# Router from two-part f16 operands, and a new order of divisions, turned rows and heads in a two-layer decoder

## The chip, the cores and the metric

The kernel runs as one program on the 8 cores of a Trainium2 chip. Every core computes 128 of the 1,024 output rows. The metric is the time on the device of the slowest core, in microseconds (us). On a core, PE is the engine for matrix products, DVE the vector engine, ACT the scalar engine (ScalarE), POOL GpSimd, SP the engine that starts most of the transfers. Each engine works through its own list of instructions in order; engines wait for each other by semaphores.

## What is computed

A decoder of two layers on x (2 x 512 x 128) with a context of 2 x 77 x 128. Each of the six blocks adds to x what it makes from the normalised x. Cut to the blocks that the change touches:

```python
# layer 0, cross attention: 16 heads of 8, keys and values from the context
att = softmax(einsum('bxhd,byhd->bhxy', q, k) * scale)
x = x + einsum('bhxy,byhd->bxhd', att, v).reshape(B, SQ, H) @ Wout.T + bout
# layer 0, experts: 8 experts, the two best of each row
logits = einsum('nh,eh->ne', xt, router_w)
scores, expert_idx = top_k(softmax(logits), 2)
h = einsum('nh,ehd->end', xt, up_proj)
hidden = silu(h[..., :D]) * h[..., D:]
out = einsum('ne,enh->nh', gate, einsum('end,edh->enh', hidden, down_proj))
# layer 1, cross attention: 8 heads of 64, keys from x and latents
attn = softmax(einsum('bhid,bhjd->bhij', q, k))
out = einsum('bhij,bhjd->bhid', attn, v) ... @ Wout
```

Ahead of them stands a decaying attention (layer 0), between them a gated attention with a moving average (layer 1), and behind them a feed-forward block with ternary weights.

## The kernel before

Everything is written out by hand: each engine has one list, and the order in the lists is the order of the code. Rows are kept in eight tiles of 128 (`X[:, t, :]`, `NT` = 8, `TB` = 4 tiles of each of the two sequences). PSUM is one tile `banks` of eight banks, `B(i)`, and the numbers of banks in use are written out.

**Layer 0, cross attention.** The eight tiles are taken as four halves (`HALF` = 4, two tiles each, h = 0 to 3). For each half PE makes scores for the maxima (line 879), turns the negative maxima (`turn_neg`, line 900), makes the scores again in three chunks of keys (`products0`, line 918), adds the maxima (`less_max`, line 931), and multiplies the exponentials with the values (`values0`, line 948, three rounds). ACT makes the exponentials (line 551). DVE takes the maxima (line 1383), divides (`divide0`, lines 1403 and 1404, one division of 128 x 128 for each of the two tiles), PE makes the output product (`out0`, line 957), DVE adds it to X (`add_out0`, line 1459), takes mean and variance (`variances2`), POOL the root (line 369), DVE normalises (`normal2`, line 1425) and PE turns the normalised rows (`turn2`, line 969). The turned rows are split in two f16 parts: ACT writes the higher part (`high2`, line 559), DVE the lower one (`low2`, line 1431), both into `xhl`; ACT copies the turned rows in fp32 too (`copy2`, line 564, into `xT`), for the router alone.

Even halves use bank 6 for values and output product, odd ones bank 7 (`HALF_BANK`); the turned maxima of the odd halves use bank 6 as well (`NEG_BANK`). So `turn_neg(3)` waits until DVE has added the first half's output, and so do the values of the third half:

```python
if h == 3:
    pe.wait_ge(x_done, NB + 1)      # turn_neg
if c == 0 and h >= 2:
    pe.wait_ge(x_done, NB + h - 1)  # values0
```

**Experts.** For each of the two sequences (b) and each of the eight experts, n = 0 to 15: PE makes `ups(n)` (line 1005: two outputs, each from three f16 products high x high, high x low, low x high), ACT the silu (line 622), DVE the hidden product (line 1500), PE `downs(n)` (line 1020), ACT weighs by the gate (line 633), DVE adds (line 1508). The router (`router(b)`, line 975) stands behind `ups(0)` for the first sequence and behind `downs(5)` for the second. DVE reads its logits (`read_logits`, line 1468, `lg_read`) and chooses. The first router writes bank 3, which is also a bank of `ups(2)`, so `ups(2)` waits for `lg_read`.

**Layer 1, cross attention.** Eight heads, h = 0 to 7, on PE: `scores1(h)` (line 1210) into one of three pairs of banks, `turn_p(h)` (lines 1217 and 1218: the scaled weights turned), `values1(h)` (line 1228, bank 6), `out1(h)` (line 1233). DVE takes the maximum (line 1741), scales (line 1747) and copies the values out of bank 6 (`copy_o`, line 1757); ACT makes the exponential (line 745) and copies the turned weights (line 752). `values1(h)` waits for `copy_o(h-1)`.

Of the kernel before, what the change touches and what calls it, by code (L numbers as in the profile page):

```python
# [105 lines left out]
def program(nc, a, out):  # L106
    ctx = ExitStack()
    with ctx:
        def sb(name, shape, dt=F32):
            return ctx.enter_context(nc.sbuf_tensor(name, shape, dt))  # L110
# [7 lines left out]
        def B(i):  # L118
            return banks[:, i, :]
# [53 lines left out]

        xhl = sb("xhl", [P, 2, NT * P], F16)
        uphl = sb("uphl", [P, 2, NE, 2 * FE], F16)
        qk0 = sb("qk0", [P, 3])
        lam = sb("lam", [P, 1])
        decay = sb("decay", [P, SEQ])
# [97 lines left out]
        ker_ready, bias_added = sem("ker_ready"), sem("bias_added")  # L276
        x_high, x_low = sem("x_high"), sem("x_low")
        up_high, up_low = sem("up_high"), sem("up_low")
        rot_ready = sem("rot_ready")
        wsum_ready = sem("wsum_ready")  # L280
        wtern = sem("wtern")
# [10 lines left out]
        ind_ready, neg_empty, neg_ready, negT_ready, negT_copied = [sem(n) for n in ("ind_ready", "neg_empty", "neg_ready", "negT_ready", "negT_copied")]  # L292
        st_ready, e_out, v_round, o_used, x2_ready = sem("st_ready"), sem("e_out"), sem("v_round"), sem("o_used"), sem("x2_ready")
        var2, rstd2, shift2, z2_ready, zT2_ready = sem("var2"), sem("rstd2"), sem("shift2"), sem("z2_ready"), sem("zT2_ready")
        x2_high, x2_low, xT2_copied = sem("x2_high"), sem("x2_low"), sem("xT2_copied")
        x_biased = sem("x_biased")
        x_done = sem("x_done")
        decay_set = sem("decay_set")
# [170 lines left out]
        def _(act):  # L469
# [88 lines left out]
                part = PARTS2[h]  # L558
                act.activation(xhl[:, 0, part], B(TURN2_BANK[h])[:, 0:part.stop - part.start], ACT.Copy, scale=X_UP).then_inc(x2_high, 1)

            def copy2(h):
                act.wait_ge(x2_low, h + 1)
                part = PARTS2[h]
                act.activation(xT[:, part], B(TURN2_BANK[h])[:, 0:part.stop - part.start], ACT.Copy).then_inc(xT2_copied, 1)

            def normal2(h):

                act.wait_ge(shift2, h - 1)
# [17 lines left out]
            for h in range(HALF):  # L586
                copy_negT(h)
                if h == 0:
                    high_q(1)
                    expert_weights(0)  # L590
                if h == 1:
                    expert_weights(1)
                exp0(h, 0, 0)
                exp0(h, 0, 1)
                if h == 3:
                    high2(0)
                exp0(h, 2, 0)
                exp0(h, 2, 1)
                if h == 1:
                    magnitudes()  # L600
            copy2(0)
            high2(1)
            copy2(1)

            def second_weight(b):

# [43 lines left out]
            for n in range(2 * NE):  # L650
                silu(n)
                if n == 1:
                    second_weight(0)
                if n == 4:
                    normal2(2)
                    normal2(3)
                if n >= 2:
                    weigh(n - 2)
                if n == 5:
                    high2(2)  # L660
                if n == 6:
                    copy2(2)
                if n == 8:
                    second_weight(1)
                if n == 10:
                    rest_out()
                if n == NE + 5:
                    turn(0)
# [104 lines left out]
        def _(pe):  # L773
# [196 lines left out]
                ins.then_inc(zT2_ready, 1)  # L970

            def router(b):
                pe.wait_ge(xT2_copied, b + 2)
                for t in range(TB * b, TB * b + TB):
                    ins = mm(B(LG_BANK[b])[:, NE * (t % TB):NE * (t % TB) + NE], xT[:, P * t:P * t + P], w_mid[:, M_RT:M_RT + NE], start=True, stop=True)
                ins.then_inc(lg_ready, 1)

            def rest():
# [9 lines left out]
            def ups(n):  # L988
                b, e = n // NE, n % NE
                if n == 0:  # L990
                    pe.wait_ge(up_low, 4)
                    pe.wait_ge(xT2_copied, 1)
                if n == 1:
                    pe.wait_ge(xT2_copied, 2)
# [12 lines left out]
                ins.then_inc(up_ready, 1)  # L1007
# [51 lines left out]
            for h in range(1, HALF):  # L1059
                last = h == HALF - 1  # L1060
                products0(h, 0, (0, 1), None if last else 4 * h + 4)
                turn_neg(h)
                products0(h, 1, (0, 1))
                if not last:
                    scores0(4 * h + 5)
                less_max(h, (0, 1))
                values0(h - 1, 0)
                if last:
                    turn2(0)
                    values0(h - 1, 1)  # L1070
                    out0(h - 2)
                products0(h, 0, (2,), None if last else 4 * h + 6)
                less_max(h, (2,), (0,))
                if not last:
                    values0(h - 1, 1)
                products0(h, 1, (2,), None if last else 4 * h + 7)
                less_max(h, (2,), (1,))
                if h == 2:
                    out0(0)
                values0(h - 1, 2)  # L1080
            values0(HALF - 1, 0)
            turn2(1)
            values0(HALF - 1, 1)
# [136 lines left out]
            def values1(h):  # L1220
                pe.wait_ge(tp_copied, h + 1)
                pe.wait_ge(tc_copied, h + 1)
                if h >= 1:
                    pe.wait_ge(o1_copied, h)
                o = B(6)[:, 0:P]
                for c in range(KCH):
                    rows = P if c < TB else CTX
                    ins = mm(o, kvX[0:rows, c, :], pT1[0:rows, h % 2, c, :], start=(c == 0), stop=(c == TB))  # L1228
                ins.then_inc(pv_ready, 1)
# [6 lines left out]

            scores1(0)
            scores1(1)
            pe.wait_ge(qk_low, 4)
            pe.wait_ge(kv_made, 1)  # L1240
            for h in range(H1):
                turn_p(h)
                if h + 2 < H1:
                    scores1(h + 2)
                if h >= 1:
                    values1(h - 1)
                if h >= 2:
                    out1(h - 2)
# [21 lines left out]
        def _(dve):  # L1270
# [194 lines left out]
            def read_logits(b):  # L1465
                ts = slice(TB * b, TB * b + TB)
                dve.wait_ge(lg_ready, b + 1)
                dve.tensor_copy(lg[:, ts, :], B(LG_BANK[b])[:, 0:TB * NE].rearrange("p (t e) -> p t e", e=NE)).then_inc(lg_read, 1)

            def choose(b):  # L1470

# [47 lines left out]
            for h in range(HALF - 1):  # L1519
                if h == 1:  # L1520
                    low_weights(0, 0)
                    low_weights(0, 1)
                max0(4 * h + 4)
                if h == 0:
                    low_q(1)
                if h == 2:
                    divide0(0, 0)
                max0(4 * h + 5)
                if h == 2:
                    divide0(0, 1)  # L1530
# [12 lines left out]
                negate_max(h + 1)  # L1543
            add_out0(0)
            variances2(0)
            divide0(1, 0)
            normal2(0)
            divide0(1, 1)
            low2(0)
            add_out0(1)  # L1550
            variances2(1)
            normal2(1)
            divide0(2, 0)
            low2(1)
            divide0(2, 1)
            divide0(3, 0)
            divide0(3, 1)
# [196 lines left out]

            def copy_o(h):
                dve.wait_ge(pv_ready, h + 1)
                dve.tensor_copy(oT1[:, h % 2, :], B(6)[:, 0:P]).then_inc(o1_copied, 1)  # L1757

            max1(0)
            max1(1)  # L1760
            scale_p(0)
            for h in range(H1):
                copy_pc(h)
                if h + 1 < H1:
# [108 lines left out]
```

## Time and profile before

| | us |
|---|---|
| median of three runs | 173.63 |
| the profiled execution | 174.39 |
| its span on core 7, the slowest | 172.6 |
| its span on cores 0 to 7 | 170.8, 169.2, 169.4, 172.4, 169.8, 172.4, 169.1, 172.6 |
| busy on core 7: PE, DVE, ACT, POOL | 158.2, 129.2, 96.2, 29.1 |

The profile is of one execution. The span is counted on each core from its first to its last instruction; the execution's own time is longer by what lies around that. Line numbers are those of the kernel before. A row of a timeline holds the start, the time from the first start to the last end, engine, line, operation, output and inputs, shape and count; in brackets stands how long the engine had been idle before and who released it. PE's instructions overlap: the next one starts about 0.16 us before the recorded end of the one ahead.

### The profile page before, as it was taken

How to read it: one execution, taken by the hardware profiler on the slowest of the kernel's cores; microseconds unless marked ns; L12 is line 12 of the kernel's file. 1: busy time of each engine (PE TensorE's matmuls, PEld its weight loads, DVE VectorE, ACT ScalarE, POOL GpSimd, SP SyncE). 2: the span in 40 equal slices, each digit the busy share in tenths (PEclk: the TensorE clock that was granted, in tenths of full speed). 3: DMA queues.
4: the chain of work that ended last, by engine and by line, in shares of the span. 5: the costliest groups of instructions: out<-in, count | busy, mean ns of one | idle time of the engine just before them, and what ended most of it. 6: DMA issues, size and time to landing. Idle time of an engine off the chain costs nothing.

```text
span 172.6 us, 3512 instructions; the slowest of 8 cores (169.1 to 172.6 us)
## 1 busy us (share of the span) xinstructions
PE 158.2 (92%) x1304; PEld 106.0 (61%) x1304; DVE 129.2 (75%) x370; ACT 96.2 (56%) x217; POOL 29.1 (17%) x72
## 2 busy tenths in 40 slices
PE   6979988999999989999899999989997599999982
PEld 2336833535556546777677776547964368899871
DVE  0288768678697778995999998779899957774660
ACT  2159155476762645399786979277663625656021
POOL 3073368760001010030002000500003000000110
PEclk9999999999999999999999999999999969999999
DMA  4619995000000000000000000000000000000000
GB/s 83 186 32 277 287 351 235 2 4 0 0 6 4 0 4 0 0 0 6 0 0 4 0 2 0 0 4 0 2 0 0 0 0 4 0 0 4 0 0 15
DMA packets 1832, 6.52 MB, mean 38 GB/s; under 512 B 331, under 2 KB 664, under 8 KB 1432
## 3 DMA queue, kind: packets, MB, share of 16 engines
q1 hardware_dynamic: 1528, 6.15, 11.3%
q10 hardware_dynamic: 288, 0.16, 0.4%
q8 instruction: 10, 0.16, 0.4%
q14 instruction: 6, 0.05, 0.1%
HBM read 6.24 MB, written 0.07 MB: 37 GB/s over the span
## 4 chain that ended last, share of the span: by engine, by line
PE 62%; DVE 19%; ACT 6%; DMA 4%; issue 4%; POOL 3%; DVEq 0%; ACTq 0%
PE banks L1005 12%; PE banks L1020 9%; PE banks L1228 6%; PE banks L948 4%; DMA X<-in_x 4%; PE banks L918 4%; PE banks L1210 3%; PE banks L1217 3%; PE banks L784 2%; POOL rs L369 2%; PE banks L879 2%; PE banks L1031 2%; PE banks L779 2%; DVE mx L1383 2%; PE banks L794 2%
## 5 line engine op out<-in xcount | busy, mean ns | idle before, releaser
L369 POOL TENSOR_TENSOR rs<-ve,half 128x2 f32<-128x2 f32 (+3 forms) x14 | 12.3, 879 | 127.9 <-DVE ve L1415 34.8
L784 PE MATMUL banks<-dense 128*128 128x512 bf16 (+1 forms) x93 | 25.4, 392 | 1.4 <-POOL dense L359 1.3
L1005 PE MATMUL banks<-xhl,uphl 128*128 128x512 f16 x96 | 23.3, 379 | 0.0
L633 ACT ACTIVATE turned<-banks,gate 128x128 f32<-128x128 f32 x60 | 17.3, 381 | 1.8 <-PE banks L1020 1.3
L1020 PEld LDWEIGHTS banks<-w_dn,hid 128*128 128x128 f32 x128 | 16.5, 191 | 2.8 <-issue 1.2
L1020 PE MATMUL banks<-w_dn,hid 128*128 128x128 f32 x128 | 17.1, 276 | 0.2 <-ACT turned L633 0.2
L1383 DVE TENSOR_REDUCE mx<-banks 128x8 f32<-128x616 f32 x16 | 12.7, 797 | 5.1 <-PE banks L879 4.9
L551 ACT ACTIVATE turned<-banks 103x1024 f32<-103x1024 f32 (+1 forms) x16 | 12.2, 810 | 7.0 <-PE banks L931 7.0
L784 PEld LDWEIGHTS banks<-dense 128*128 128x128 bf16 x93 | 9.3, 110 | 11.0 <-issue 4.2
L1005 PEld LDWEIGHTS banks<-xhl,uphl 128*128 128x128 f16 x96 | 9.3, 100 | 8.1 <-issue 0.4
L1500 DVE SCALAR_TENSOR_TENSOR hid<-banks,queries 128x512 f32<-128x512 f32 x16 | 11.0, 685 | 1.1 <-ACT queries L622 1.1
L622 ACT ACTIVATE queries<-banks 128x512 f32<-128x512 f32 x16 | 9.7, 609 | 3.2 <-PE banks L1005 3.1
L1508 DVE TENSOR_TENSOR X<-turned,X 128x512 f32<-128x512 f32 x15 | 10.3, 686 | 1.3 <-ACT turned L633 1.1
L745 ACT ACTIVATE w_up<-banks,mx 128x589 f32<-128x589 f32 x8 | 6.0, 753 | 9.3 <-DVE mx L1742 9.2
L918 PE MATMUL banks<-xhl,KS 32*103 32x256 f16 (+1 forms) x144 | 10.6, 276 | 0.5 <-DVE mx L1383 0.2
L1228 PE MATMUL banks<-late,kvX 128*128 128x128 f32 (+1 forms) x80 | 10.7, 280 | 0.3 <-DVE oT L1757 0.3
L493 ACT ACTIVATE Z<-X,shift,rs 128x128 f32<-128x128 f32 x16 | 6.6, 482 | 7.2 <-DVE shift L1305 7.2
L918 PEld LDWEIGHTS banks<-xhl,KS 32*103 32x103 f16 (+1 forms) x144 | 6.9, 121 | 5.7 <-ACT turned L551 3.2
L1228 PEld LDWEIGHTS banks<-late,kvX 128*128 128x128 f32 (+1 forms) x80 | 9.6, 191 | 1.0 <-issue 0.4
L1283 DVE BATCH_NORM_STATS2 st<-X 128x6 f32<-128x128 f32 x20 | 4.4, 281 | 7.7 <-DMA X<-in_x 7.6
L879 PE MATMUL banks<-KS,xhl 32*128 32x308 f16 x96 | 8.6, 291 | 0.9 <-DVE xhl L1366 0.6
L1210 PE MATMUL banks<-kvhl,qkhl 128*128 128x512 f16 (+1 forms) x48 | 8.1, 311 | 0.0
(271 smaller groups left out, 316.7 us busy)
## 6 DMA issues: line engine op xcount, KB each, us to landing
bias<-in_rows SPq DMA_DIRECT2D x1, 1152.0 KB, 12.7
w_up<-in_up SPq DMA_DIRECT2D x1, 1024.0 KB, 10.9
w_heads<-in_heads SPq DMA_DIRECT2D x1, 1024.0 KB, 15.4
w_mid<-in_mid SPq DMA_DIRECT2D x1, 676.0 KB, 7.7
X<-in_x SPq DMA_DIRECT2D x2, 256.0 KB, 7.0
w_dn<-in_down SPq DMA_DIRECT2D x1, 512.0 KB, 11.7
w_ffn<-in_ffn SPq DMA_DIRECT2D x1, 512.0 KB, 13.5
early<-in_early SPq DMA_DIRECT2D x1, 487.0 KB, 8.2
```

The lines of the kernel that those rows point to most:

```text
L369: pool.tensor_tensor(o, i, half[0:o.shape[0], 0:o.shape[1]], ALU.pow).then_inc(done, 1)
L551: act.activation(pT0[0:rows, h % 2, c0:c0 + n, 2 * j:2 * j + 2, :].rearrange("p c j q -> p j c q"), banks[0:rows, 2 * j:2 * j + 2, 0:n * H ...
L633: ins = act.activation(weighted[:, n % 2, P * i:P * i + P], B(DOWN_BANK[n % 2])[:, P * i:P * i + P], ACT.Copy, scale=gate[:, t, e:e + 1])
L784: mm(B(o)[:, 0:width], dense[:, 0:P], dense[:, 0:width], start=True, stop=True)
L879: ins = mm(B(at + i)[:, 0:M_COLS], xhl[strip, x, P * t:P * t + P], KS[strip, m, t // TB, :], start=(p == 0), stop=(p == 2))
L918: mm(B(2 * j + i)[0:CH_ROWS[c], HP * k:HP * k + HP], KS[strip, m, h // 2, CH_AT[c]:CH_AT[c] + CH_ROWS[c]], xhl[strip, x, HP * h:HP * h + H ...
L1005: ins = mm(o, uphl[:, w, e, FE * s:FE * s + FE], xhl[:, x, SEQ * b:SEQ * b + SEQ], start=(p == 0), stop=(p == 2))
L1020: ins = mm(B(DOWN_BANK[n % 2])[:, P * i:P * i + P], hid[:, n % 2, P * i:P * i + P], w_dn[:, e, :], start=True, stop=True)
L1210: ins = mm(pair[h % 3][:, k0:k1], qkhl[:, x, h, :], kvhl[:, m, k0:k1], start=(p == 0), stop=(p == 2))
L1228: ins = mm(o, kvX[0:rows, c, :], pT1[0:rows, h % 2, c, :], start=(c == 0), stop=(c == TB))
L1383: dve.tensor_reduce(mx0[:, t // 2 % 2, t % 2, 2 * HPS * j:2 * HPS * (j + 1)].rearrange("p (s h) -> p s h", s=2), banks[:, at:at + 2, 0:M_C ...
L1500: dve.scalar_tensor_tensor(hid[:, n % 2, :], B(VAL_BANK[n % 3]), UP_BACK, sg[:, n % 2, :], ALU.mult, ALU.mult).then_inc(hid_ready, 1)
```

## The change

1. The router takes f16 parts. Its weight (8 columns) is split into `rthl`, the higher part by ACT behind the magnitudes, the lower by DVE. `router(b)` makes three products for each tile from `xhl` and `rthl`, waits for the lower part of the rows (`x2_low`) in place of the fp32 copy, and `read_logits` scales back. The three `copy2` and their semaphore are gone.
2. On DVE both divisions of the second half (`divide0(1, 0)`, `divide0(1, 1)`) come ahead of the first half's output addition, both additions and variances come together, then both normalisations and both lower parts, and then the four last divisions.
3. On PE `turn2(0)` moves out of the last half's loop, behind its last round of the third half's values. On ACT `high2(0)` moves behind the last exponential.
4. In layer 1's cross attention `scores1(2)` comes ahead of the first `turn_p`, and DVE's `scale_p(1)` directly behind `scale_p(0)`.
5. The last head's values go to bank 4 and no longer wait for `copy_o(6)`.

```diff
             def router(b):
-                pe.wait_ge(xT2_copied, b + 2)
+                pe.wait_ge(x2_low, b + 2)
+                if b == 0:
+                    pe.wait_ge(rt_low, 1)
                 for t in range(TB * b, TB * b + TB):
-                    ins = mm(B(LG_BANK[b])[...], xT[:, P * t:P * t + P], w_mid[:, M_RT:M_RT + NE], start=True, stop=True)
+                    for p, (x, w) in enumerate(PASSES):
+                        ins = mm(B(LG_BANK[b])[...], xhl[:, x, P * t:P * t + P], rthl[:, w, :],
+                                 start=(p == 0), stop=(p == 2))
...
                 values0(h - 1, 0)
                 if last:
-                    turn2(0)
                     values0(h - 1, 1)
                     out0(h - 2)
...
                 values0(h - 1, 2)
+            turn2(0)
             values0(HALF - 1, 0)
             turn2(1)
...
+            dve.wait_ge(rt_high, 1)
+            dve.scalar_tensor_tensor(rthl[:, 1, :], ..., ALU.mult, ALU.subtract).then_inc(rt_low, 1)
+            divide0(1, 0)
+            divide0(1, 1)
             add_out0(0)
             variances2(0)
-            divide0(1, 0)
-            normal2(0)
-            divide0(1, 1)
-            low2(0)
             add_out0(1)
             variances2(1)
+            normal2(0)
             normal2(1)
+            low2(0)
+            low2(1)
             divide0(2, 0)
-            low2(1)
             divide0(2, 1)
...
             scores1(0)
             scores1(1)
+            scores1(2)
             pe.wait_ge(qk_low, 4)
...
-                if h + 2 < H1:
+                if 3 <= h + 2 < H1:
                     scores1(h + 2)
...
             def values1(h):
-                if h >= 1:
+                if 1 <= h < H1 - 1:
                     pe.wait_ge(o1_copied, h)
-                o = B(6)[:, 0:P]
+                o = B(4 if h == H1 - 1 else 6)[:, 0:P]
```

DVE's list behind the last maxima, before (`neg` the negative maxima, `rd` and `oT` a division, `X` the output addition, `st`, `mv`, `ve` mean and variance, `Z` the normalised rows):

```order
L1396 SCALAR_TENSOR_TENSOR neg<-mx,neg 128x8x4
L1459 TENSOR_TENSOR X<-banks,X 128x256
L1410 BN_STATS st<-X 128x6 x2
L1413 BN_AGGR mv<-st 128x2 x2
L1415 TENSOR_SCALAR ve<-mv 128x2
L1403 RECIPROCAL rd<-banks 128x128
L1404 TENSOR_TENSOR oT<-banks,rd 128x128
L1425 TENSOR_SCALAR Z<-X,mv,rs 128x128 x2
```

The same place after the change (line numbers of the changed kernel):

```order
L1391 SCALAR_TENSOR_TENSOR neg<-mx,neg 128x8x4
L1541 SCALAR_TENSOR_TENSOR rthl<-w_mid,rthl 128x8
L1398 RECIPROCAL rd<-banks 128x128
L1399 TENSOR_TENSOR oT<-banks,rd 128x128
L1398 RECIPROCAL rd<-banks 128x128
L1399 TENSOR_TENSOR oT<-banks,rd 128x128
L1454 TENSOR_TENSOR X<-banks,X 128x256
```

The addition into X stood directly behind the negative maxima; now the router's lower part and both divisions stand between.

PE's list from the turned maxima of the last half, before (`neg` turned with `identb`; `turned` and `V` or `summer` are a round of values; `con,Z` are the turned rows of a half):

```order
L900 MATMUL banks<-identb,neg 128x128 x2
L918 MATMUL banks<-xhl,KS 103x256 x12
L931 MATMUL banks<-negT,ind 103x256 x8
L948 MATMUL banks<-turned,V 32x256 x4
L948 MATMUL banks<-turned,summer 32x256 x4
L969 MATMUL banks<-con,Z 128x128 x2
L948 MATMUL banks<-turned,V 32x256 x4
L948 MATMUL banks<-turned,summer 32x256 x4
L957 MATMUL banks<-w_mid,oT 128x128 x2
```

After:

```order
L893 MATMUL banks<-identb,neg 128x128 x2
L911 MATMUL banks<-xhl,KS 103x256 x12
L924 MATMUL banks<-negT,ind 103x256 x8
L941 MATMUL banks<-turned,V 32x256 x4
L941 MATMUL banks<-turned,summer 32x256 x4
L941 MATMUL banks<-turned,V 32x256 x4
L941 MATMUL banks<-turned,summer 32x256 x4
L950 MATMUL banks<-w_mid,oT 128x128 x2
```

The turned rows of the first half are gone from between the two rounds of values; the output product of the second half (`w_mid,oT`) still stands behind both rounds, and all of it behind the turned maxima.

## Rows read from the trace of the kernel before

**Rows 1.** Cores: span and mean granted TensorE clock, cores 0 and 7.

```profile
core 0: 170.8 us, clock 0.999
core 7: 172.6 us, clock 0.990
```

**Rows 2.** Timeline of PE, core 7, 53 to 69 us (columns as told above).

```profile
53.69 0.61 PE L948 MATMUL banks<-turned,summer 102*32 102x256 f32 x8
...
55.02 0.28 PE L900 MATMUL banks<-identb,neg 128*128 128x128 bf16 x2
...
56.25 0.64 PE L948 MATMUL banks<-turned,V 103*32 103x256 f32 x8
...
58.62 0.71 PE L957 MATMUL banks<-w_mid,oT 128*128 128x128 f32 x4
...
62.34 0.44 PE L969 MATMUL banks<-con,Z 128*128 128x128 f32 x2 [0.55 <-DVE Z L1425]
...
64.57 1.47 PE L1005 MATMUL banks<-xhl,uphl 128*128 128x512 f16 x6
...
68.42 1.46 PE L1005 MATMUL banks<-xhl,uphl 128*128 128x512 f16 x6
```

**Rows 3.** Timeline of DVE, core 7, 53 to 68 us.

```profile
53.80 0.42 DVE L1459 TENSOR_TENSOR X<-banks,X 128x256 f32<-128x256 f32 x1
...
61.68 0.60 DVE L1425 TENSOR_SCALAR Z<-X,mv,rs 128x128 f32<-128x128 f32 x2 [0.82 <-POOL rs L369]
...
63.39 0.41 DVE L1431 SCALAR_TENSOR_TENSOR xhl<-banks,xhl 128x256 f16<-128x256 f32 x1
...
66.11 0.95 DVE L1403 RECIPROCAL rd<-banks 128x128 f32<-128x128 f32 x1
...
67.29 0.68 DVE L1500 SCALAR_TENSOR_TENSOR hid<-banks,queries 128x512 f32<-128x512 f32 x1
67.89 0.18 DVE L1468 COPY lg<-banks 128x32 f32<-128x32 f32 x1
```

**Rows 4.** Chain that ended last, core 7: start, length, engine and line.

```profile
57.32 0.37 PE banks L969 x2
```

**Rows 5.** Groups by line: count | busy us, mean ns of one | idle before.

```profile
L1005 PEld LDWEIGHTS banks<-xhl,uphl 128*128 128x128 f16 x96 | 9.3, 100 | 8.1 <-issue 0.4
...
L975 PEld LDWEIGHTS banks<-w_mid,queries 128*128 128x128 f32 x16 | 2.0, 191 | 0.8 <-ACT queries L564 0.7
```

**Rows 6.** Timeline of PE, core 7, around the second router.

```profile
81.53 1.05 PE L1020 MATMUL banks<-w_dn,hid 128*128 128x128 f32 x8
83.10 1.06 PE L975 MATMUL banks<-w_mid,queries 128*128 128x8 f32 x8 [0.51 <-ACT queries L564]
84.01 1.46 PE L1005 MATMUL banks<-xhl,uphl 128*128 128x512 f16 x6
```

**Rows 7.** Timeline of PE, core 7, layer 1's cross attention.

```profile
131.40 0.30 PE L1183 MATMUL banks<-con,kvX 128*128 128x128 f32 x1 [1.05 <-DVE kvX L1704]
...
134.61 1.68 PE L1210 MATMUL banks<-kvhl,qkhl 128*128 128x512 f16 x12
138.31 0.88 PE L1217 MATMUL banks<-con,w_up 128*128 128x128 f32 x4 [2.02 <-DVE w_up L1747]
...
146.53 0.60 PE L1217 MATMUL banks<-con,w_up 128*128 128x128 f32 x4
...
158.88 1.35 PE L1228 MATMUL banks<-late,kvX 128*128 128x128 f32 x10 [0.25 <-DVE oT L1757]
```

**Rows 8.** Timeline of PE, core 0, first and fourth turned weights.

```profile
137.71 0.63 PE L1217 MATMUL banks<-con,w_up 128*128 128x128 f32 x4 [2.02 <-DVE w_up L1747]
...
144.74 0.60 PE L1217 MATMUL banks<-con,w_up 128*128 128x128 f32 x4
```

**Rows 9.** Stretch of core 7: length, busy us of PE, PEld, DVE, ACT, POOL, granted clock, DMA.

```profile
138.30:142.00 3.70, 3.69 (x17) 2.67 (x18) 1.81 (x5) 0.70 (x2) 0.00 (x0) 0.54 0.00 0
```

**Rows 10.** Groups by line, as in rows 5.

```profile
L1741 DVE TENSOR_REDUCE mx<-banks 128x1 f32<-128x589 f32 x8 | 6.1, 764 | 0.6 <-PE banks L1210 0.6
```

More of the change, by code:

```diff
@@ L175, in program @@
         uphl = sb("uphl", [P, 2, NE, 2 * FE], F16)
+        rthl = sb("rthl", [P, 2, NE], F16)
         qk0 = sb("qk0", [P, 3])
@@ L278, in program @@
         up_high, up_low = sem("up_high"), sem("up_low")
+        rt_high, rt_low = sem("rt_high"), sem("rt_low")
         rot_ready = sem("rot_ready")
@@ L294, in program @@
         var2, rstd2, shift2, z2_ready, zT2_ready = sem("var2"), sem("rstd2"), sem("shift2"), sem("z2_ready"), sem("zT2_ready")
-        x2_high, x2_low, xT2_copied = sem("x2_high"), sem("x2_low"), sem("xT2_copied")
+        x2_high, x2_low = sem("x2_high"), sem("x2_low")
         x_biased = sem("x_biased")
@@ L559, in high2 @@
                 act.activation(xhl[:, 0, part], B(TURN2_BANK[h])[:, 0:part.stop - part.start], ACT.Copy, scale=X_UP).then_inc(x2_high, 1)
[L561 to L564, printed above, removed]
             def normal2(h):
@@ L594, in _ @@
                 exp0(h, 0, 1)
-                if h == 3:
-                    high2(0)
                 exp0(h, 2, 0)
@@ L600, in _ @@
                     magnitudes()
-            copy2(0)
+                    act.activation(rthl[:, 0, :], w_mid[:, M_RT:M_RT + NE], ACT.Copy, scale=W_UP).then_inc(rt_high, 1)
+            high2(0)
             high2(1)
-            copy2(1)
             def second_weight(b):
@@ L660, in _ @@
                     high2(2)
-                if n == 6:
-                    copy2(2)
                 if n == 8:
@@ L972, in router @@
             def router(b):
-                pe.wait_ge(xT2_copied, b + 2)
+                pe.wait_ge(x2_low, b + 2)
+                if b == 0:
+                    pe.wait_ge(rt_low, 1)
                 for t in range(TB * b, TB * b + TB):
-                    ins = mm(B(LG_BANK[b])[:, NE * (t % TB):NE * (t % TB) + NE], xT[:, P * t:P * t + P], w_mid[:, M_RT:M_RT + NE], start=True, stop=True)
+                    for p, (x, w) in enumerate(PASSES):
+                        ins = mm(B(LG_BANK[b])[:, NE * (t % TB):NE * (t % TB) + NE], xhl[:, x, P * t:P * t + P], rthl[:, w, :],
+                                 start=(p == 0), stop=(p == 2))
                 ins.then_inc(lg_ready, 1)
@@ L991, in ups @@
                     pe.wait_ge(up_low, 4)
-                    pe.wait_ge(xT2_copied, 1)
-                if n == 1:
-                    pe.wait_ge(xT2_copied, 2)
                 if n == 2:
@@ L1467, in read_logits @@
                 dve.wait_ge(lg_ready, b + 1)
-                dve.tensor_copy(lg[:, ts, :], B(LG_BANK[b])[:, 0:TB * NE].rearrange("p (t e) -> p t e", e=NE)).then_inc(lg_read, 1)
+                dve.tensor_scalar(lg[:, ts, :], B(LG_BANK[b])[:, 0:TB * NE].rearrange("p (t e) -> p t e", e=NE), UP_BACK, None,
+                                  ALU.mult).then_inc(lg_read, 1)
             def choose(b):
@@ L1543, in _ @@
                 negate_max(h + 1)
+            dve.wait_ge(rt_high, 1)
+            dve.scalar_tensor_tensor(rthl[:, 1, :], w_mid[:, M_RT:M_RT + NE], W_UP, rthl[:, 0, :], ALU.mult, ALU.subtract).then_inc(rt_low, 1)
+            divide0(1, 0)
+            divide0(1, 1)
             add_out0(0)
             variances2(0)
-            divide0(1, 0)
-            normal2(0)
-            divide0(1, 1)
-            low2(0)
             add_out0(1)
             variances2(1)
+            normal2(0)
             normal2(1)
+            low2(0)
+            low2(1)
             divide0(2, 0)
-            low2(1)
             divide0(2, 1)
@@ L1756, in copy_o @@
                 dve.wait_ge(pv_ready, h + 1)
-                dve.tensor_copy(oT1[:, h % 2, :], B(6)[:, 0:P]).then_inc(o1_copied, 1)
+                dve.tensor_copy(oT1[:, h % 2, :], B(4 if h == H1 - 1 else 6)[:, 0:P]).then_inc(o1_copied, 1)
             max1(0)
@@ L1761, in _ @@
             scale_p(0)
+            scale_p(1)
             for h in range(H1):
                 copy_pc(h)
-                if h + 1 < H1:
+                if 2 <= h + 1 < H1:
                     scale_p(h + 1)
```

## Prediction, made before the changed kernel ran

> **What bounds the kernel now.** I read the cores first. The two rows shown are a core that kept its clock and the slowest one [rows 1]: mean granted clock 0.999 against 0.990. Three cores (3, 5, 7) read 0.990 and are the three slowest. The profiled execution took 174.39 us, 1.79 us more than core 7's span; the median of the three runs shown is 173.63, or 0.76 us less. I make the sum in the profiled execution and take 0.76 off at the end.
>
> Next, the chain that ended last and the timeline of PE on core 7. From 53 to 104 us the chain lies almost wholly on PE, one matmul behind the other; PE stands idle only twice there, 0.55 us at 62.34 [rows 2] and 0.51 us at 83.10 [rows 6]. So in this stretch whatever keeps PE waiting is paid in full. DVE in the same stretch [rows 3] runs just beside PE: what matters is which of its results PE asks for first. In the last attention PE is again the bound, except for one gap of 2.02 us before the first turned weights [rows 7].
>
> **The change, part by part.**
>
> *Divisions of the second half first.* In the old order DVE adds the first half's output (line 1459) at 53.80 and is done at 54.22 [rows 3]. PE's turned maxima of the last half (line 900) start at 55.02 [rows 2] and wait for nothing, although `turn_neg(3)` asks for that addition (`x_done`, bank 6). In the new order two divisions stand ahead of it. The first needs the last values of the second half, whose matmuls end at 53.69 + 0.61 = 54.30 [rows 2]. So: 54.4 for the start, 1.18 us for each division (66.11 to 67.29 [rows 3]), 0.42 for the addition: 54.4 + 2.36 + 0.42 = 57.2. PE holds at 55.02 until about 57.25, a new wait of 2.2 us. PE takes instructions in order, so everything of the last half stands behind it.
>
> What is late next: the product that DVE's second addition reads (line 957) ended 4.31 us after the turned maxima (59.33 against 55.02 [rows 2]). Without the turned rows moved out of this stretch (0.37 [rows 4]) that is 3.94, so 61.2. From that product to the point where DVE could normalise took 61.68 - 0.82 - 59.33 = 1.53 us [rows 2, 3], so 62.7, and two normalised tiles take 0.60: 63.3. PE gets to the turned rows (`turn2(0)`, now behind the scores and the third chunk) sooner: old 55.02 to 61.79 (62.34 less its idle 0.55) less 0.37 and less one round of values, about 1.0 (half of 56.25 to 58.62 less 0.37 [rows 2]), is 5.4, so 62.65. A wait of 0.7 us replaces the old one of 0.55. Then turned rows 0.37, values about 0.9, and 62.34 to 64.57 = 2.23 as before [rows 2]: the first expert starts at about 66.9 instead of 64.57, **2.3 us late**.
>
> DVE now does both lower parts ahead of the four last divisions. The second ended 63.39 + 0.41 = 63.80, 1.02 us after its turned rows (62.34 + 0.44) [rows 2, 3]. New: those end near 65.1, so 66.1. Four divisions of 1.18 make 70.8; the hidden product takes 0.60 to the next start (67.29 to 67.89), and reading the logits 0.18 [rows 3]: 71.5. The third expert (`ups(2)`) waits for just that read (`lg_read`), and PE is there at 66.9 + 3.85 (64.57 to 68.42 [rows 2]) = 70.75. So another 0.8: the third expert starts at 71.5 instead of 68.42, **+3.1**. The expert loop behind it is bound by PE, so that stays.
>
> *Router from f16 parts.* Four fp32 matmuls become twelve f16 ones, and ScalarE's three fp32 copies (line 564) go. The first router's length doesn't count: PE waits 0.8 right behind it. The second waited 0.51 for such a copy; with the part of the preceding matmul that would have overlapped (0.16) that is 0.67, and the lower part that replaces it as condition is there before, since the copy itself waited for it (`copy2`, `x2_low`). Its own length was 84.01 - 83.10 = 0.91 [rows 6] for 8 passes, 0.114 each, with weight loads of 191 ns; f16 loads show 100 ns [rows 5]. At the same overlap a pass is 0.06 us, twelve 0.72: 0.2 less. Bounds: no overlap at all, 1.2; twice the overlap, 0.36. I take 0.72, since it follows the nearest row: **-0.87** (-0.4 to -1.2). The two small instructions that make the weight's parts run under waits (DVE idles from about 54 to 54.4 for its first division; ScalarE does its one behind the magnitudes, a head and a half ahead): 0, or 0.2 each, a small instruction's length as for the logits, if the cover went.
>
> The Trainium skill ("TensorE: Matmul & The Clock Gate", section "LDWEIGHTS (loading the stationary operand)") counts a weight load as its columns over 1.2 GHz whatever the type, which makes, as an estimate from that page, 107 ns for 128 columns and 1.28 us for twelve. By it the second router would lose 0.37 instead of winning 0.2, and the sum would be 0.6 higher. The rows do not speak for it, as fp32 passes of the same columns come every 0.114 us with loads of 191 ns.
>
> *Third head's scores ahead.* They move into the gap of 2.02 us [rows 7], where PE is free; they need only queries that are ready by then. From the first turned weights to the fourth it takes 144.74 - 137.71 = 7.03 us on core 0 [rows 8]. Two heads' scores are recorded with 1.68 [rows 7], one so with about 0.8; at most that and a short wait behind it go, 1.0. But the third head's maximum (0.76 [rows 10]), exponential and scaling still come behind the first head's work on DVE and ScalarE, and PE, now sooner at the third turned weights, waits for them: nothing is the lower bound. Between the ends, nearer the upper one, as only one of the chain's links is behind new work, I take **-0.65**.
>
> *Last head's values in another bank.* They no longer wait for the copy of the head before: idle 0.25 at 158.88 [rows 7], with the overlap of 0.16: **-0.42**.
>
> *The clock.* From 138.3 to 142 core 7 got 0.54 of the clock [rows 9], that is mostly the lower level, 1.2 GHz; the gap of 2.02 us stands ahead of it. First to fourth turned weights took 146.53 - 138.31 = 8.22 there against 7.03 on core 0 [rows 7, 8]: 1.19 us for the low clock. All eight cores had that gap, three fell. The gap of 1.05 at 131.40 [rows 7] brought no fall on any. Filled with one head's scores the old gap shrinks to about 1.25, nearer to the second: I take the fall as gone, **-1.19**. The new wait of 2.2 us on PE is like the first, so some cores should fall there: with three in eight, and the four cores of the longest spans (0, 3, 5, 7) deciding the time, one of them falls with about 0.85. Price by the same row, in a stretch where PE is the bound: **+1.3** (0 to 1.85, half of the row's 3.7 us).
>
> Sum: 174.39 + 3.1 - 0.87 - 0.65 - 0.42 - 1.19 + 1.3 = 175.66; less 0.76, **174.9 us** on the scale of the median, +0.7%.
>
> **Rivals.**
> 1. PE keeps its clock through the new wait, on the late cores at least: 174.9 - 1.3 = 173.6, no change at all. For it: five of eight cores kept theirs through 2.02 us.
> 2. The fall in the last attention stays as well, on the core that decides: 176.1. For it: there is still a gap of about 1.25 us, with short ones behind it.
> 3. Slower. The low clock is renewed: the wait of 2.2 us is followed by 0.7 and 0.8 us, and PE stays at the lower level until the expert loop. The stretch from 57 to 71 us would then pay three times 1.2 instead of once, +2.4: 177.3. It is over 2% from about 7 us at the low level on. Against it: the one fall in the rows was over by 142 us [rows 9].
> 4. Faster. The new wait isn't there, if the addition's result isn't what PE holds for at line 900. Then only the savings are left: 173.63 - 0.87 - 0.65 - 0.42 - 1.19 = 170.5, and up to 0.5 less. Against it: the code asks for `x_done` there, and again at the values behind it, and the divisions stand ahead of it on every core.
>
> **How the numbers follow.** Forecast 0.50; rival 1 0.22; rival 2 0.12; rival 3 0.08; rival 4 0.08. The predicted time is the forecast's, 174.9. The range leaves out rivals 3 and 4 and keeps rivals 1 and 2 with the router's and the scores' bounds (about 1.2 down from rival 1, 0.7 up from rival 2): 172.4 to 176.8. A measurement of this kernel can tell about 2%, 3.5 us, from no change: faster than 170.2 needs rival 4 and its last half microsecond, 0.05; slower than 177.1 is rival 3 and a little of rival 2, 0.10; within 2%, 0.85.
>
> **What would show it.** PE's line for the turned maxima of the last half should show about 2.2 us idle with DVE's addition as releaser; the turned rows 0.7, the third expert 0.8 with the logits' read; the second router none. DVE should stand idle some 3 us between the second half's divisions and its second addition. In the last attention the gap should read about 1.25, and the last head's values none. The clock should read half speed for some 3 us behind 57 us on some cores and nowhere in the last attention. The prediction falls if the turned maxima start without a wait, or if DVE's lateness is made good before the third expert.

## The result and the profile after

The changed kernel takes 176.81 us, the median of five runs (176.23 to 177.26), against 173.63 before: a ratio of 1.0185 with an interval of 1.0157 to 1.0214. The forecast was 174.9, the range ended at 176.8. The profiled execution took 176.81 us as well. Line numbers in this section are those of the changed kernel: turned maxima L893, values L941, output product L950, turned rows L962, experts' ups L999, router L971, downs L1014, DVE's addition L1454, its reading of the logits L1463.

The view of the cores of the changed kernel answers to [rows 1]: the span from the first to the last instruction, and the mean granted clock.

```profile
core 0: 172.3 us, clock 0.990
core 1: 170.8 us, clock 1.000
core 2: 171.8 us, clock 0.990
core 3: 174.9 us, clock 0.980
core 4: 171.7 us, clock 0.990
core 5: 174.5 us, clock 0.976
core 6: 171.0 us, clock 1.000
core 7: 172.9 us, clock 0.990
```

Before, three cores read 0.990. Now six lie at 0.990 or below, and two of them, 3 and 5, lost twice as much of the clock as the other four; these two set the time. The same holds in the other four runs: the slowest core there has a mean clock of 0.97 to 0.98. Over the five runs 31 of 40 readings lie at 0.99 or below and 10 of them at 0.98 or below, at least one in every run, and not always on the same cores (3 and 5 here, 6 alone in another run, 3 and 4 in a third). Where the clock went shows in a line of the page, the granted clock in 40 slices of the slowest core, in tenths of full speed:

```profile
PEclk9999999999999579999999999999999999999999
```

All of it is lost in one place, from about 57 to 65 us. The timeline of PE there on core 3 (start, length, engine, line, operation, output and inputs, shape, count, in brackets the idle time ahead and what ended it) answers to [rows 2]:

```profile
53.17 0.61 PE L941 MATMUL banks<-turned,summer 102*32 102x256 f32 x8
...
56.81 0.37 PE L893 MATMUL banks<-identb,neg 128*128 128x128 bf16 x2 [2.23 <-DVE X L1454]
...
62.55 1.15 PE L950 MATMUL banks<-w_mid,oT 128*128 128x128 f32 x4
...
65.80 0.44 PE L962 MATMUL banks<-con,Z 128*128 128x128 f32 x2 [0.50 <-DVE Z L1420]
...
69.40 1.47 PE L999 MATMUL banks<-xhl,uphl 128*128 128x512 f16 x6
70.71 0.45 PE L971 MATMUL banks<-rthl,xhl 128*128 128x8 f16 x12
71.01 1.46 PE L999 MATMUL banks<-xhl,uphl 128*128 128x512 f16 x6
```

The turned maxima, which waited for nothing before, wait 2.23 us for DVE's addition, on all eight cores. DVE's timeline on core 3 shows why, and answers to [rows 3]: two divisions stand ahead of the addition at 56.25.

```profile
53.85 0.96 DVE L1398 RECIPROCAL rd<-banks 128x128 f32<-128x128 f32 x1 [0.41 <-PE banks L941]
...
55.05 0.95 DVE L1398 RECIPROCAL rd<-banks 128x128 f32<-128x128 f32 x1
...
56.25 0.41 DVE L1454 TENSOR_TENSOR X<-banks,X 128x256 f32<-128x256 f32 x1
...
63.80 0.42 DVE L1454 TENSOR_TENSOR X<-banks,X 128x256 f32<-128x256 f32 x1 [6.14 <-PE banks L950]
...
73.75 0.18 DVE L1463 TENSOR_SCALAR lg<-banks 128x32 f32<-128x32 f32 x1
```

PE starts again at 56.81 and runs at half speed, at 1.2 GHz, the lower of the clock's two levels. The stretches of core 3 (length, busy time with count of PE, PEld, DVE, ACT and POOL, granted clock, DMA share, GB/s) answer to [rows 9]:

```profile
53.70:56.80 3.10, 0.88 (x16) 0.63 (x13) 2.84 (x6) 0.00 (x0) 0.00 (x0) 0.98 0.00 0
56.80:63.60 6.80, 6.79 (x58) 3.92 (x58) 0.80 (x5) 2.32 (x3) 0.73 (x1) 0.51 0.00 0
63.60:65.80 2.20, 1.70 (x34) 0.83 (x33) 1.83 (x8) 1.08 (x2) 0.48 (x1) 1.00 0.00 0
```

From the start of the turned maxima to that of the turned rows it takes 8.99 us on core 3 (56.81 to 65.80). Core 1 kept its clock, and core 0 fell less; their timelines of PE give the same two points. Core 1:

```profile
55.81 0.27 PE L893 MATMUL banks<-identb,neg 128*128 128x128 bf16 x2 [2.23 <-DVE X L1454]
...
61.70 0.44 PE L962 MATMUL banks<-con,Z 128*128 128x128 f32 x2 [0.50 <-DVE Z L1420]
...
65.30 1.47 PE L999 MATMUL banks<-xhl,uphl 128*128 128x512 f16 x6
```

Core 0:

```profile
55.68 0.27 PE L893 MATMUL banks<-identb,neg 128*128 128x128 bf16 x2 [2.23 <-DVE X L1454]
...
63.20 0.44 PE L962 MATMUL banks<-con,Z 128*128 128x128 f32 x2 [0.50 <-DVE Z L1420]
```

That is 5.89 without a fall, 7.52 on core 0 (+1.63) and 8.99 on core 3 (+3.10); core 5 takes 8.83 (+2.94). The mean granted clock from 55 to 70 us has the same three levels: 1.00 on cores 1 and 6, 0.89 on cores 0, 2, 4 and 7, 0.77 on cores 3 and 5.

Further on, on core 3: the third expert waits for the logits' read, the second router no longer waits for a copy (it stood with 0.51 in [rows 6]), and the first turned weights of the last attention wait 1.26 instead of 2.02 [rows 7].

```profile
73.99 1.47 PE L999 MATMUL banks<-xhl,uphl 128*128 128x512 f16 x6 [1.08 <-DVE lg L1463]
...
88.00 0.45 PE L971 MATMUL banks<-rthl,xhl 128*128 128x8 f16 x12
88.31 1.46 PE L999 MATMUL banks<-xhl,uphl 128*128 128x512 f16 x6
...
142.97 0.63 PE L1211 MATMUL banks<-con,w_up 128*128 128x128 f32 x4 [1.26 <-DVE w_up L1745]
```

Piece by piece, the slowest core after (3) against the slowest before (7). A piece runs from the start of the one matmul to the start of the other; the piece left out, from the latents to the first turned weights, has 6.91 before and 6.90 after:

| from | to | before | after | difference |
|---|---|---|---|---|
| last values of the second half | turned maxima | 1.33 | 3.64 | +2.31 |
| turned maxima | first expert | 9.55 | 12.59 | +3.04 |
| first expert | third expert | 3.85 | 4.59 | +0.74 |
| third expert | last downs | 35.74 | 35.04 | -0.70 |
| last downs | latents turned in the last attention | 27.24 | 27.04 | -0.20 |
| first turned weights | last output product | 22.31 | 19.99 | -2.32 |

The sum is +2.87. Core 3 reached the first of these points 0.52 earlier than core 7 before, and 172.6 + 2.87 - 0.52 is 174.95; its span is 174.9. The -0.20 is a wait ahead of the latents that shrank from 1.05 to 0.85 on all cores; its cause was not looked into. Of the -2.32, 1.20 was the low clock on core 7 before: core 0 before, without a fall, needed 21.11 for this piece, so the heads' two edits gave the other 1.12.

### The profile page after: what moved, and what is told of

Its sections match the earlier page's. It is cut to its first block, busy times and chain, and to the rows that moved or that the text cites. A ratio compares the mean times of both kernels' runs of the same rounds, so it can differ in the third digit from the quotient of the medians.

```text
span 174.9 us, 3528 instructions; the slowest of 8 cores (170.8 to 174.9 us)
## 1 busy us (share of the span) xinstructions
PE 158.9 (91%) x1312; PEld 105.2 (60%) x1312; DVE 128.8 (74%) x371; ACT 95.0 (54%) x215; POOL 29.2 (17%) x72
## 4 chain that ended last, share of the span: by engine, by line
PE 42%; DVE 10%; issue 2%; ACT 2%; POOL 0%; DVEq 0%
PE banks L999 10%; PE banks L1014 8%; PE banks L1222 5%; PE banks L1211 2%; PE banks L1204 2%; PE banks L1025 2%; PE banks L772 2%; DVE queries L1677 1%; PE banks L1107 1%; PE banks L1121 1%; PE banks L1227 1%; PE banks L1125 1%; PE banks L777 1%; DVE qkhl L1710 1%; DVE keys L1644 1%
## 5 line engine op out<-in xcount | busy, mean ns | idle before, releaser
L999 PE MATMUL banks<-xhl,uphl 128*128 128x512 f16 x96 | 23.3, 379 | 1.1 <-DVE lg L1463 1.1
L1014 PEld LDWEIGHTS banks<-w_dn,hid 128*128 128x128 f32 x128 | 16.4, 191 | 3.4 <-issue 2.0
L1014 PE MATMUL banks<-w_dn,hid 128*128 128x128 f32 x128 | 17.1, 276 | 0.8 <-ACT turned L628 0.5
L999 PEld LDWEIGHTS banks<-xhl,uphl 128*128 128x128 f16 x96 | 9.1, 98 | 9.4 <-DVE lg L1463 1.3
L911 PE MATMUL banks<-xhl,KS 32*103 32x256 f16 (+1 forms) x144 | 11.3, 289 | 0.5 <-DVE mx L1378 0.2
L941 PE MATMUL banks<-turned,V 103*32 103x256 f32 (+1 forms) x96 | 8.5, 431 | 0.0
```

The costliest lines, as they stand in the source:

```text
L911: mm(B(2 * j + i)[0:CH_ROWS[c], HP * k:HP * k + HP], KS[strip, m, h // 2, CH_AT[c]:CH_AT[c] + CH_ROWS[c]], xhl[strip, x, HP * h:HP * h + H ...
L1014: ins = mm(B(DOWN_BANK[n % 2])[:, P * i:P * i + P], hid[:, n % 2, P * i:P * i + P], w_dn[:, e, :], start=True, stop=True)
```

## The experiments

The first four kernels were measured beside runs of the kernel before with a median of 174.28, the last four beside runs with 173.33, so each is compared by its ratio to them; the interval of the ratio stands in brackets. Theory A: PE stands idle for the addition, the clock falls from that idle stretch, and wait and fall together are the loss. Rival B: the loss is something else that came with the edits, the f16 router or the heads above all. Rival C: the fall comes whatever PE does there.

**The addition ahead of the two divisions again, all else as changed.**

```diff
+            add_out0(0)
             divide0(1, 0)
             divide0(1, 1)
-            add_out0(0)
```

> The changed kernel with one line moved on DVE: the first half's output addition stands again ahead of the two divisions of the second half, everything else as changed. Theory A (the two divisions hold the addition that PE's turned maxima wait for; the wait of 2.23 us and the fall of the clock behind it make the loss): the turned maxima of the last half wait for nothing (2.23 in the changed kernel), no core shows a low clock between 55 and 65 us, the wait for the logits' read ahead of the third expert stays at about 1 us; time about 171.1 (173.6 before, less 1.1 for the last attention, 1.3 for the router, 1.2 for the fall before the old gap, plus about 1 for the logits' wait). Theory B (the loss comes from the new order as a whole, lower parts ahead of the last divisions, or from the router): the time stays above 175.

Measured: 171.64 us, ratio 0.9847 (0.9810 to 0.9884). On its slowest core, 7, PE shows this:

```profile
54.72 0.28 PE L893 MATMUL banks<-identb,neg 128*128 128x128 bf16 x2
...
60.61 0.44 PE L962 MATMUL banks<-con,Z 128*128 128x128 f32 x2 [0.50 <-DVE Z L1420]
...
68.81 1.47 PE L999 MATMUL banks<-xhl,uphl 128*128 128x512 f16 x6 [1.08 <-DVE lg L1463]
```

One moved line makes 3.4% (1.0185 to 0.9847). The wait at the turned maxima is gone, no core's mean clock is below 0.996, and the two later waits are as long as in the changed kernel: they cost no clock.

**Idle matmuls in the wait.** Ten matmuls of the kernel's warming stream, whose result nobody reads, stand ahead of the wait; the wait's condition stays.

```diff
                 if h == 3:
+                    stream(4, 10)
                     pe.wait_ge(x_done, NB + 1)
```

> The changed kernel with ten idle matmuls of 512 columns (0.216 us each) on PE in the wait ahead of the last half's turned maxima. The wait for the addition stays, only PE is busy in it. Theory A (the low clock comes from PE standing idle there, and costs the slowest core about 3 us beside the 2.23 of the wait): no core shows a low clock in the 15 us behind it, turned maxima at the same place; time about 173.8 (176.8 less 3). Theory C (the low clock comes from the kind of work behind the wait, or from the later waits of 0.5 and 1.08 us): clock and time stay as in the changed kernel, 176 to 177.

Measured: 173.88 us, ratio 0.9975 (0.9954 to 0.9996). PE on core 4, the slowest:

```profile
54.59 2.33 PE L777 MATMUL banks<-dense 128*128 128x512 bf16 x10
...
56.80 0.28 PE L894 MATMUL banks<-identb,neg 128*128 128x128 bf16 x2
...
62.70 0.44 PE L963 MATMUL banks<-con,Z 128*128 128x128 f32 x2 [0.51 <-DVE Z L1421]
```

The turned maxima start 3.54 us behind the last values of the second half (53.26), against 3.64 in the changed kernel, so nearly the whole wait is still there. But the turned rows follow 5.90 us behind, as on the core that kept its clock, and no core's mean clock is below 0.996. So C falls: the fall comes with PE's idleness in the wait. The two runs together split the loss: 0.9847 to 0.9975 is the wait, 1.28% or 2.2 us; 0.9975 to 1.0185 is the fall on the slowest core, 2.1% or 3.6 us. The second figure is the less sure one, as the two kernels were measured beside different runs of the kernel before: the times themselves differ by 2.9 us, and the spans of the slowest cores by 3.1 (174.9 and 171.8).

**Router and heads with the old order.** The kernel before with the f16 router and both edits of the heads; ACT's, PE's and DVE's order around the second half stays as it was. The core of the difference to the changed kernel:

```diff
+            add_out0(0)
+            variances2(0)
             divide0(1, 0)
+            normal2(0)
             divide0(1, 1)
-            add_out0(0)
-            variances2(0)
+            low2(0)
...
```

> The kernel before with the f16 router and the two changes in the last attention only; divisions, turned rows and lower parts in the old order. Theory A: the turned maxima of the last half and the third expert wait for nothing, the wait of 0.55 us for the second half's normalised rows is back; second router without a wait and 0.6 us shorter (-1.3), last attention -1.1 and no fall of the clock there (-1.2): about 170.1, faster than before by 2%. Theory B (router and heads bring the loss): over 174.

Measured: 170.62 us, ratio 0.9798 (0.9761 to 0.9836). On core 5, one of its two slowest, PE waits only once from 52 to 75 us, 0.55 as in [rows 2], and the third expert, for which the logits' read comes in time, doesn't wait:

```profile
61.60 0.44 PE L963 MATMUL banks<-con,Z 128*128 128x128 f32 x2 [0.55 <-DVE Z L1421]
```

B falls. The other edits win 2.0%, and the new order on top of them costs 3.95% (1.0185 over 0.9798).

**The new order alone.** The kernel before, with only the order changed (the copies for the fp32 router stay, behind the upper parts).

```diff
-            add_out0(0)
-            variances2(0)
             divide0(1, 0)
-            normal2(0)
             divide0(1, 1)
-            low2(0)
+            add_out0(0)
+            variances2(0)
...
```

> The kernel before with the new order alone (both divisions of the second half first, additions, normalisations and lower parts together, first turned rows moved); fp32 router and last attention as before. Theory A: wait of 2.2 us at the turned maxima, 0.5 at the first turned rows, about 1 at the third expert, a low clock behind the first on most cores for 3.4 us or twice that (1.6 or 3 us); the old gap of 2.02 us and its fall stay too: 173.6 + 3 + 3 = 179.6, between 177.5 and 180.5. Theory B (order free, the loss elsewhere): 173 to 174.5.

Measured: 179.77 us, ratio 1.0330 (1.0297 to 1.0363). PE on core 5, the slowest:

```profile
56.35 0.37 PE L899 MATMUL banks<-identb,neg 128*128 128x128 bf16 x2 [2.23 <-DVE X L1458]
65.19 0.44 PE L968 MATMUL banks<-con,Z 128*128 128x128 f32 x2 [0.50 <-DVE Z L1424]
73.39 1.47 PE L1004 MATMUL banks<-xhl,uphl 128*128 128x512 f16 x6 [0.58 <-DVE lg L1467]
...
143.30 0.63 PE L1216 MATMUL banks<-con,w_up 128*128 128x128 f32 x4 [2.02 <-DVE w_up L1746]
```

From 55 to 70 us seven of eight cores lose clock (four of them read 0.77, three 0.89), and behind the old gap of 2.02, from 138 to 150 us, six of eight (0.86 each). The time came out as expected, the logits' wait did not: 0.58 and not about 1. With the f16 router it is 1.08, so what the first router saves comes back there.

**One division ahead instead of two**, all else as changed: the wait halves.

```diff
             divide0(1, 0)
-            divide0(1, 1)
             add_out0(0)
+            divide0(1, 1)
```

> The changed kernel with the addition between the two divisions of the second half, so that one division stands ahead of it instead of two. Theory A (the wait is the divisions ahead of the addition; the clock falls behind a long idle stretch of PE only): turned maxima wait 1.04 us (2.23 less one division of 1.19), no low clock behind it, as the gap of 1.05 us of the kernel before brought none; time 171.64 of the run without any wait there plus 1.04 = 172.7. Theory D (a fall comes with any new wait at that place, whatever its length): low clock behind 1.04 us on most cores, 174.3 to 175.8.

Measured: 173.50 us, ratio 0.9982 (0.9940 to 1.0024). The wait is 1.04, as long as expected. Core 0 and core 3 have it alike, and only the first falls. Core 0, the slowest:

```profile
54.45 0.27 PE L893 MATMUL banks<-identb,neg 128*128 128x128 bf16 x2 [1.04 <-DVE X L1454]
61.98 0.44 PE L962 MATMUL banks<-con,Z 128*128 128x128 f32 x2 [0.51 <-DVE Z L1420]
```

Core 3:

```profile
53.66 0.27 PE L893 MATMUL banks<-identb,neg 128*128 128x128 bf16 x2 [1.04 <-DVE X L1454]
59.55 0.44 PE L962 MATMUL banks<-con,Z 128*128 128x128 f32 x2 [0.51 <-DVE Z L1420]
```

7.53 against 5.89: cores 0 and 2 lose 1.64 us, six cores nothing. Neither expectation of the clock came true: A said no fall behind so short a wait, the rival D there said most cores. Of the eight runs behind the median, four had no core below 0.999 and took 172.3 to 172.5 us, near A's 172.7; in the other four one to three cores fell, and they took 173.0 to 174.4. So the shorter wait makes the fall rarer, it doesn't exclude it.

**The second half's values ahead of the second turned rows**, on top of router and heads with the old order, to take the last wait of 0.55.

```diff
             values0(HALF - 1, 0)
-            turn2(1)
             values0(HALF - 1, 1)
+            turn2(1)
```

> The kernel before with router and heads changed and the old order (170.62), and on PE the second round of the last half's values (0.88 us) ahead of the second half's turned rows, which waited 0.55 us for their normalised rows. Theory A (PE's waits in this stretch are paid in full): that wait goes, a short one of 0.1 to 0.2 us for the lower part comes ahead of the first expert; 170.2. If DVE's or ScalarE's chain decides there instead of PE's order: 170.6, unchanged, with the wait moved to the first expert.

Measured: 170.34 us, ratio 0.9814 (0.9781 to 0.9846). The wait at the turned rows is gone, and another one stands at the third expert, for the logits' read; both expectations had looked for one at the first. On core 6, the slowest:

```profile
67.73 1.47 PE L1000 MATMUL banks<-xhl,uphl 128*128 128x512 f16 x6 [0.68 <-DVE lg L1464]
```

From the turned maxima to the third expert it takes 13.20 here (54.53 to 67.73) and 13.11 with router and heads in the old order (54.28 to 67.39): the wait only moved, to a point that DVE decides. By its interval the time is the same as router and heads with the old order. These two are the best versions here, both about 2% faster than the kernel before.

**The heads alone** (third head's scores ahead, last head's values in bank 4), in the kernel before.

```diff
-                if h >= 1:
+                if 1 <= h < H1 - 1:
...
-                o = B(6)[:, 0:P]
+                o = B(4 if h == H1 - 1 else 6)[:, 0:P]
...
+            scores1(2)
...
-                if h + 2 < H1:
+                if 3 <= h + 2 < H1:
...
+            scale_p(1)
...
```

> The kernel before with the two changes in the last attention alone (third head's scores ahead, last head's values in another bank). Theory A: gap ahead of the first turned weights 1.26 instead of 2.02 us, no low clock behind it on any core, last head's values without a wait: 1.1 for the order and up to 1.2 for the clock, 171.4 to 172.4. If the clock's fall there cost nothing: 172.6.

Measured: 171.38 us, ratio 0.9874 (0.9837 to 0.9911). The gap reads 1.26 on core 1, the slowest, and no core's mean clock is below 0.997 in the profiled run:

```profile
137.75 0.63 PE L1217 MATMUL banks<-con,w_up 128*128 128x128 f32 x4 [1.26 <-DVE w_up L1748]
```

The gain of 1.26%, 2.2 us, is about what the two edits (1.12) and the fall behind the old gap (1.20) make together.

**The router alone**, in the kernel before.

```diff
-                pe.wait_ge(xT2_copied, b + 2)
+                pe.wait_ge(x2_low, b + 2)
...
-                    ins = mm(B(LG_BANK[b])[:, NE * (t % TB):NE * (t % TB) + NE], xT[:, P * t:P * t + P], w_mid[:, M_RT:M_RT + NE], start=True, stop=True)
+                    for p, (x, w) in enumerate(PASSES):
+                        ins = mm(B(LG_BANK[b])[:, NE * (t % TB):NE * (t % TB) + NE], xhl[:, x, P * t:P * t + P], rthl[:, w, :],
+                                 start=(p == 0), stop=(p == 2))
...
```

> The kernel before with the f16 router alone, old order and old last attention. Theory A: second router without a wait and 0.31 instead of 0.91 us long, -1.3 from PE's list; the end of the expert loop gives some 0.3 back to ScalarE's weighing (as in the run of both); the gap of 2.02 us and its fall stay: 172.5 to 173.0.

Measured: 172.55 us, ratio 0.9963 (0.9936 to 0.9990), or -0.6 us. The gap of 2.02 stays, and four of eight cores fall behind it; on core 3, the slowest, PE and the stretch show

```profile
136.66 0.63 PE L1212 MATMUL banks<-con,w_up 128*128 128x128 f32 x4 [2.02 <-DVE w_up L1745]
...
138.00:142.00 4.00, 3.75 (x19) 2.70 (x18) 2.91 (x7) 1.37 (x4) 0.00 (x0) 0.57 0.01 4
```

## Why the prediction was right and wrong

**The step that failed** is the new low clock, "+1.3 (0 to 1.85, half of the row's 3.7 us)". It is a term of the sum that was mis-sized. On core 3 it measured 3.10, on core 5 2.94, by the run with idle matmuls between 2.9 and 3.6. That a core would fall, and where, was said, with "some cores" for what became six of eight. But the price came from one row of before, a low stretch of 3.7 us [rows 9], and the row of after is 6.80 us at 0.51. Four cores paid 1.63, inside the bounds; the slowest core is the one that pays most, and it paid about twice that, more than the upper bound of 1.85. With 3.1 for 1.3, the forecast of 174.9 would have been 176.7. That this comes so near 176.81 is in part luck: among profiled executions the sum would have been 177.46 against 176.81, and what made it smaller, above all core 3's start 0.52 earlier and the -0.20 of the table, stood in no term; it happens to be about the 0.76 that was taken off for the median.

Rival 3, with 177.3, lies nearer to the measured time than the forecast. It had the right length, and its point of decision held: it put a loss of 2% at about 7 us of low clock, and 6.8 us came out as 1.85%. Its mechanism did not hold. It wanted the low clock renewed by the waits of 0.7 and 0.8 behind the first. The turned rows' wait came at 65.80, when core 3 had been at full clock since 63.60, the experts' wait later still, and in the run with the addition first both waits are there with no fall.

**The wait at the turned maxima**: 2.2 said, 2.23 measured; 2.2 us by the difference of two runs. The step to the first expert, 2.3 us late, was right but for the fall: from the turned maxima core 1, which kept its clock, takes 9.49, and the prediction's steps made 9.65 (66.9 less 57.25).

**The later waits**: 0.7 and 0.8 said, 0.50 and 1.08 measured, of the right sign and by the right releasers. The second is longer because the first router is shorter than reckoned, and it had to be waited out anyway. From the first expert to the third it became 0.74 longer, 0.8 was said. So the third expert is where it was put but for the clock. "Whatever keeps PE waiting is paid in full" was too strong: taking the wait of 0.55 away, in the run with the second half's values ahead, gained nothing, since the logits' read then held the third expert. DVE's "some 3 us" of idle time ahead of the second addition reads 6.14 on core 3, and 3.03 on core 1, which kept its clock: the difference is the low clock again.

**The router**: -0.87 said. The length of twelve passes was taken as 0.72, bounds 0.36 to 1.2; it is 0.31 (88.00 to 88.31), or about 25 ns for each pass, outside the bounds. By the formula of the Trainium skill ("TensorE: Matmul & The Clock Gate", section "LDWEIGHTS (loading the stationary operand)") it would be 1.28, as an estimate from that page; the trace doesn't agree. The estimate left out the section behind it on that page ("Weight-path perf modes — Fast Weight Load (FWL) and DoubleRow"), which has loads of 128 weights of a type other than fp32 sped up. Between the third expert and the expert behind the second router, 1.27 us went (15.59 before, 14.32 after). About half of it came back at the end of the loop, which the prediction had bound by PE: PE now waits twice at the last downs (L1014), 0.27 and 0.47 us, the second time for ScalarE, where it waited once, 0.18. What stayed is 0.70 on core 3 and 0.6 in the run of the router alone. So the term came out near its size by luck, from two errors that cancel.

**The heads**: -0.65 and -0.42 said. From the first to the fourth turned weights core 1 takes 6.39 (138.87 to 145.26) against 7.03 [rows 8], -0.64; both edits together gave 1.12 against 1.07. The **old fall** is gone, as said: no core loses clock behind the gap of 1.26, in the changed kernel or in the heads alone. The reason given for it, that a gap of 1.05 had brought no fall on any core, was weaker than it looked: in another place 1.04 brought one on two of eight.

## What to carry to other kernels

When TensorE bounds the time and a change makes it wait in the middle of dense work, price the wait and the clock behind it apart, and take the clock's price for the slowest of all cores: the time is that of the core with the longest fall, not of a typical one, and in each of the changed kernel's five runs at least one core's mean clock was down to 0.98 or below. A single low stretch in the trace of before is no upper bound for its length elsewhere. And in a list in which an engine frees a bank for another, what the other engine asks for first stands first: here two divisions of 1.2 us ahead of an addition of 0.4 cost more than the router's and the heads' edits won.

## What the runs showed of the hardware that was not expected

- The low clock lasted 6.80 us on core 3 at 0.51 while PE was busy for 6.79 of them. Of eight cores with the same wait of 2.23, two paid nothing, four 1.6 and two about 3.0.
- An idle stretch of 1.04 us brought a fall on two of eight cores, one of 1.26 elsewhere on none, one of 2.02 on three of eight before, on four with the router alone and on six with the new order alone.
- A 128-column f16 weight load with a matmul of 8 columns behind it comes every 25 ns at the full clock (twelve in 0.30 us, 70.71 to 71.01), where the fp32 passes took 114 ns [rows 6].

The long falls differ from the short ones in where they begin. On core 3 the clock falls 0.2 us ahead of PE's restart, on core 5 0.4 behind it. On cores 0, 2, 4 and 7, whose low stretch is half as long, it falls 1.1 to 1.6 us behind the restart, in the middle of dense work. Two stretches of core 0, where PE started again at 55.68, show it:

```profile
55.70:57.20 1.50, 1.50 (x30) 1.13 (x34) 0.77 (x5) 0.58 (x2) 0.58 (x1) 1.00 0.00 0
57.40:60.40 3.00, 3.00 (x29) 1.32 (x22) 0.00 (x0) 1.54 (x2) 0.00 (x0) 0.50 0.00 0
```

With the new order alone it is the same: four long falls begin 0.45 us ahead to 0.2 behind the restart, three short ones 1.8 to 2.0 behind it. Behind the old gap of 2.02 in the kernel before it is not so: all three falls there were short, though two of them, on cores 5 and 7, began within 0.25 of the restart. So the cause of the difference stays open; no kernel was made to find it.
